# Split halves transposed by DMA, and second maxima subtracted by products, in a two-attention tower

**Profiler page.** How to read it: one execution, slowest core, us unless ns; L and a number is a source line. 1 busy time by engine, 2 the same in 40 slices (tenths; PEclk the granted TensorE clock), 3 DMA queues, 4 the chain that set the end, 5 groups by cost and what they waited for, 6 DMA issues and landing times. The chain is left out here.

```text
span 3199.0 us, 105150 instructions
## 1 busy us (share of the span) xinstructions
PE 2948.9 (92%) x43470; PEld 2052.6 (64%) x43470; DVE 2526.8 (79%) x4877; ACT 2029.7 (63%) x5004; POOL 1899.4 (59%) x1913
## 2 busy tenths in 40 slices
PE   3999999999999999999999999999999999999985
PEld 1566666666666666666666666666666666666663
DVE  3688888788878878888878878888878887888864
ACT  2456666666666666666666666666666666666654
POOL 2766656666656666656666656666656666656651
PEclk8999999999999999999999999999999999999987
DMA  2000001110101110101110101110101110001000
GB/s 82 15 28 27 28 21 34 35 33 27 34 14 35 34 33 27 33 15 34 35 33 27 32 17 33 35 33 27 34 15 34 34 33 27 26 23 33 28 27 27
DMA packets 98974, 96.35 MB, mean 30 GB/s; under 512 B 33985, under 2 KB 85442, under 8 KB 98498
## 3 DMA queue, kind: packets, MB, share of 16 engines
q1 hardware_dynamic: 86210, 56.06, 5.8%
q0 software_dynamic: 12288, 33.57, 3.6%
HBM read 39.20 MB, written 16.78 MB: 17 GB/s over the span
## 5 line engine op out<-in xcount | busy, mean ns | idle before, releaser
L503 ACT ACTIVATE f<-scores,bias 128x128 f32<-128x128 f32 x2048 | 592.3, 397 | 7.3 <-DVE bias L694 7.3
L376 POOL TENSOR_TENSOR e_lo<-e_f,e_hi 128x1024 f16<-128x1024 f32 x256 | 545.6, 2131 | 22.0
L539 ACT ACTIVATE e_f<-scores 128x1024 f32<-128x1024 f32 x256 | 262.2, 1024 | 389.5 <-PE scores L832 365.0
L362 POOL TENSOR_SCALAR_AFFINE_SELECT e_f<-e_f 128x1024 f32<-128x1024 f32 x256 | 282.0, 1102 | 262.9 <-ACT e_f L539 262.3
L473 ACT ACTIVATE q_hi<-ring,bias_qk 128x512 f16<-128x512 f32 x256 | 176.1, 688 | 412.9 <-PE ring L712 412.9
L712 PE MATMUL ring<-xT_hi,w_hi 128*128 128x512 f16 x1024 | 389.9, 381 | 50.3 <-DVE xT_lo L587 44.5
L712 PE MATMUL ring<-xT_lo,w_hi 128*128 128x512 f16 x1024 | 389.3, 380 | 0.0
L712 PE MATMUL ring<-xT_hi,w_lo 128*128 128x512 f16 x1024 | 388.9, 380 | 0.0
L689 DVE TENSOR_REDUCE neg_max<-scores 128x8 f32<-128x1024 f32 x256 | 312.3, 1220 | 52.9 <-PE scores L862 52.7
L653 DVE TENSOR_REDUCE sum<-f 128x8 f32<-128x1024 f32 x256 | 309.5, 1209 | 6.1 <-ACT f L503 6.1
L396 POOL TENSOR_TENSOR rstd<-rstd,pow_half 128x1 f32<-128x1 f32 x128 | 71.9, 562 | 407.7 <-DVE rstd L634 407.6
(11 more groups left out here) (155 smaller groups left out, 9187.9 us busy)
## 6 DMA issues: line engine op xcount, KB each, us to landing
k2p<-qk SPq DMA_DIRECT2D x1024, 16.0 KB, 1.9
h<-h SPq DMA_DIRECT2D x32, 512.0 KB, 3.8
out_dram<-y SPq DMA_DIRECT2D x32, 512.0 KB, 3.0
rows<-in_L_tok_weight_dram,idx POOLq DMA_INDIRECT x128
res<-in_L_tok_weight_dram,idx POOLq DMA_INDIRECT x128
q_hi<-in_L_attn_Wq_dram SPq DMA_DIRECT2D x1, 1024.0 KB
q_lo<-in_L_attn_Wk_dram SPq DMA_DIRECT2D x1, 1024.0 KB
k_hi<-in_L_attn_Wv_dram SPq DMA_DIRECT2D x1, 1024.0 KB
```

The source lines that it names most:

```text
L362: nc.gpsimd.affine_select(out=ef, in_=ef, compare_op=ALU.is_ge, fill=0.0, base=0, pattern=[[0, 2 * C4], [1, P]], channel_multiplier=-1).th ...
L376: nc.gpsimd.tensor_tensor(e_lo[:, w % 2].rearrange("p b c n -> p (b c n)"), e_f[:, w % 2].rearrange("p b c n -> p (b c n)"), e_hi[:, w % 2 ...
L503: ins = nc.scalar.activation(f[:, t % 2, c, h], EF[:, h // 4, h % 4 * P:(h % 4 + 1) * P], ACT.Exp, scale=SCALE2, bias=bias2[:, h:h + 1])
L539: nc.scalar.activation(e_f[:, w % 2].rearrange("p b c n -> p b (c n)"), AB[:], ACT.Exp, scale=SCALE1).then_inc(e_exp, 1)
```

**Timings so far.**

| what | value |
|---|---|
| time, median of 3 runs | 3196.4 us (3194.23 to 3200.13) |
| the profiled execution's own time | 3200.75 us, span 3199.0 us |
| TensorE busy | 2948.9 us (92%) |
| VectorE busy | 2526.8 us (79%) |
| ScalarE busy | 2029.7 us (63%) |
| GpSimd busy | 1899.4 us (59%) |
| mean granted TensorE clock | 0.984 of full speed |
| ScalarE: eviction of v, of o (128x512) | 622 ns, 627 ns |
| VectorE: remainder of o (128x512) | 681 ns |
| ScalarE: exponentials of the second attention | 592.3 us in 2,048 instructions |
| ScalarE: exponentials of the first attention (128x1024) | 262.2 us in 256 instructions |
| VectorE: maxima scaled into a bias | 140.9 us in 256 instructions |

**Task.**

```
h = weight[token_ids]
h = h + attn(layernorm(h))        # q, k, v = x @ W + b; softmax over a causal window of 64; out @ Wo + bo
h = h + ffn(layernorm(h))
...
def ffn(x):
    q, k, v = split_heads(x @ Wq), split_heads(x @ Wk), split_heads(x @ Wv)
    attn = softmax(einsum('bqd,bkd->bkq', q, k) / sqrt(D), axis=-1)
    z = l2_normalize(merge(einsum('bkq,bkv->bqv', attn, v)) @ Wo)
    return gelu(l2_normalize(z @ Wff), approximate=False)
```

**Change tried.** The three transposing jobs leave TensorE and the four PSUM banks. ScalarE and VectorE now split the untransposed values, in SBUF, into a high part and a remainder (`x_hi`/`x_lo`, `x2_hi`/`x2_lo`, `o_hi`/`o_lo`); SyncE's queue then transposes each of the two by a DMA from SBUF to SBUF. The split of xn moves to the front part of its step. `xT` gets two buffers; `x2` and the splits have one. The store of y and the copy of h2 to h3 now come at the end of their step on SyncE's queue, behind the k2p copies and the transposes. In the second attention the negated maxima become bfloat16 and are added to the scores in PSUM by two products with the identity at the end of the step (`less_max2`), and one exponential of 128x1024 without a bias, at the beginning of the next step, replaces eight of 128x128. The normed rows now overwrite the gathered ones.

```diff
-    FIRST = [["x2T", "k", "wo"], ["qk2", "k", "wf"]]
-    SECOND = [["z", "pv", "q", "v", "o"], ["v2", "pv", "q", "v", "o", "xT"]]
+    FIRST = [["x2T", "k", "wo"], ["qk2", "k", "xT", "wf"]]
+    SECOND = [["z", "pv", "q", "v", "o"], ["v2", "pv", "q", "v", "o"]]
...
+    TURNED = ("xT", "x2T", "o")
+
+    def banked(s, live, part):
+        return [job for job in jobs(s, live, part) if job[0] not in TURNED]
...
+                    for d, n in at("xT", s, live):
+
+                        if n == T // 2 - 1:
+                            b = (it - d) % 2
+                            sp.wait_ge(done["xT"], count(it, T // 2, d, T // 2))
+                            sp.sem_inc(sp_past, 1)
+                            ge(sp, made["v"], count(it, W, d, -W))
+                            sp.sem_inc(sp_past, 1)
+                            for xT, x in ((xT_hi, x_hi), (xT_lo, x_lo)):
+                                sp.dma_start_transpose(xT[:, b].rearrange("p t c n -> p (t c) n"),
+                                                       x[:].rearrange("p t n -> p (t n)")).then_inc(xT_in[b], 16)
+                    for d, t in at("x2T", s, live):
+                        sp.wait_ge(done["x2T"], count(it, T, d, t + 1))
+                        sp.sem_inc(sp_past, 1)
+                        ge(sp, made["v2"], count(it, T, d, t))
+                        sp.sem_inc(sp_past, 1)
+                        sp.dma_start_transpose(x2T_hi[:], x2_hi[:]).then_inc(x2T_in, 16)
+                        sp.dma_start_transpose(x2T_lo[:], x2_lo[:]).then_inc(x2T_in, 16)
+                    for d, n in at("o", s, live):
+
+                        e, t = n // T, n % T
+                        cs = slice(e * C4, (e + 1) * C4)
+                        sp.wait_ge(done["o"], count(it, W, d, n + 1))
+                        sp.sem_inc(sp_past, 1)
+                        ge(sp, made["wo"], count(it, T, d, t + 1 - T))
+                        sp.sem_inc(sp_past, 1)
+                        sp.dma_start_transpose(oT_hi[:, t, cs], o_hi[:]).then_inc(oT_in[t], 16)
+                        sp.dma_start_transpose(oT_lo[:, t, cs], o_lo[:]).then_inc(oT_in[t], 16)
...
+            def turned(it, kind, d, n):
+
+                if kind == "xT":
+                    act.wait_ge(xn_ok, count(it, T, d, 2 * n + 2))
+                    ge(act, xT_in[(it - d - 1) % 2], 32 * ((it - d + 1) // 2))
+                    nc.scalar.activation(x_hi[:, 2 * n:2 * n + 2], rows[:, 2 * n:2 * n + 2],
+                                         ACT.Copy).then_inc(high[kind], 1)
+                elif kind == "x2T":
+                    act.wait_ge(x2_ok, count(it, T, d, n + 1))
+                    ge(act, x2T_in, count(it, 32 * T, d, 32 * n))
+                    nc.scalar.activation(x2_hi[:], x2[:], ACT.Copy).then_inc(high[kind], 1)
+                else:
+
+                    e, t = n // T, n % T
+                    act.wait_ge(done["pv"], count(it, 2 * W, d, 2 * n + 2))
+                    ge(act, oT_in[(t - 1) % T], 64 * (it - d) + 32 * (e + (t > 0)))
+                    nc.scalar.activation(o_hi[:], o_f[:].rearrange("p a g d -> p (a g d)"),
+                                         ACT.Copy).then_inc(high[kind], 1)
...
-            def exp2(it, d, v, some):
+            def exp2(it, d, v):
 
                 t, c = v // 2, v % 2
-                act.wait_ge(m2_ok, count(it, W, d, v + 1))
+                act.wait_ge(s2_less, count(it, W, d, v + 1))
                 ge(act, made["z"], count(it, T, d, t - 1))
-                for h in some:
-                    ins = nc.scalar.activation(f[:, t % 2, c, h], EF[:, h // 4, h % 4 * P:(h % 4 + 1) * P], ACT.Exp,
-                                               scale=SCALE2, bias=bias2[:, h:h + 1])
-                ins.then_inc(f_exp, 1)
+                nc.scalar.activation(f[:, t % 2, c].rearrange("p (b m) n -> p b (m n)", b=2), EF[:], ACT.Exp,
+                                     scale=SCALE2).then_inc(f_exp, 2)
...
-                        exp2(it, d, v, range(4, 8))
+                        exp2(it, d, v)
...
-                        if kind == "v":
-                            for dd, v in at("s2", s, live):
-                                exp2(it, dd, v, range(0, 4))
...
-                    at_n = slice(2 * n * P, 2 * (n + 1) * P)
-                    nc.vector.tensor_tensor(xT_lo[:, :, at_n].rearrange("p c (t n) -> p t c n", t=2),
-                                            b.rearrange("p (t c n) -> p t c n", t=2, c=DC),
-                                            xT_hi[:, :, at_n].rearrange("p c (t n) -> p t c n", t=2),
+                    at_n = slice(2 * n, 2 * n + 2)
+                    nc.vector.tensor_tensor(x_lo[:, at_n], rows[:, at_n], x_hi[:, at_n],
                                             ALU.subtract).then_inc(done[kind], 1)
-                elif kind in ("x2T", "z"):
-                    lo, hi = (x2T_lo, x2T_hi) if kind == "x2T" else (zT_lo, zT_hi)
-                    nc.vector.tensor_tensor(lo[:].rearrange("p c n -> p (c n)"), b[:, 0:D],
-                                            hi[:].rearrange("p c n -> p (c n)"), ALU.subtract).then_inc(done[kind], 1)
+                elif kind == "x2T":
+                    nc.vector.tensor_tensor(x2_lo[:], x2[:], x2_hi[:], ALU.subtract).then_inc(done[kind], 1)
...
-                        nc.vector.tensor_reduce(out=neg_max2[:].rearrange("p (b c) -> p b c", b=2),
-                                                in_=EF[:].rearrange("p b (c n) -> p b c n", c=4),
-                                                op=ALU.max, axis=AX.X, negate=True).then_inc(m2_raw, 1)
-                        dve.wait_ge(m2_raw, count(it, W, d, v + 1))
-                        ge(dve, f_exp, count(it, 2 * W, d, 2 * v))
-                        nc.vector.tensor_scalar(bias2[:], neg_max2[:], SCALE2, None, ALU.mult).then_inc(m2_ok, 1)
+                        ge(dve, s2_less, count(it, W, d, v - 1))
+                        nc.vector.tensor_reduce(out=neg_max2[:, v % 2], in_=EF[:].rearrange("p b (c n) -> p b c n", c=4),
+                                                op=ALU.max, axis=AX.X, negate=True).then_inc(m2_ok, 1)
...
-                if kind == "xT":
-                    pe.wait_ge(xn_ok, count(it, T, d, 2 * n + 2))
-                    for a in range(2 * DC):
-                        t, c = 2 * n + a // DC, a % DC
-                        ins = TR(b[:, a * P:(a + 1) * P], xn[:, t, c * P:(c + 1) * P], ident[:])
-                elif kind in ("k", "q"):
+                if kind in ("k", "q"):
                     if kind == "k" and n == 0:
-                        pe.wait_ge(done["xT"], count(it, T // 2, d, T // 2))
-                    ins = product(b, weights(w1_hi, w1_lo, 1 if kind == "k" else 0, slice(n * P, (n + 1) * P)),
-                                  [(xT_hi[:, i], xT_lo[:, i]) for i in range(DC)])
+                        pe.wait_ge(xT_in[(it - d) % 2], 32 * ((it - d) // 2 + 1))
+                    ins = product(b.rearrange("p (t n) -> p t n", t=T), weights(w1_hi, w1_lo, 1 if kind == "k" else 0, slice(n * P, (n + 1) * P)),
+                                  [(xT_hi[:, (it - d) % 2, :, i], xT_lo[:, (it - d) % 2, :, i]) for i in range(DC)])
...
-                elif kind == "o":
-                    pe.wait_ge(done["pv"], count(it, 2 * W, d, 2 * n + 2))
-                    of = o_f[:].rearrange("p a g d -> p (a g d)")
-                    for c in range(C4):
-                        ins = TR(b[:, c * P:(c + 1) * P], of[:, c * P:(c + 1) * P], ident[:])
                 elif kind == "wo":
-                    pe.wait_ge(done["o"], count(it, W, d, T + n + 1))
+                    pe.wait_ge(oT_in[n], 64 * (it - d + 1))
...
-                elif kind == "x2T":
-                    pe.wait_ge(x2_ok, count(it, T, d, n + 1))
-                    for c in range(DC):
-                        ins = TR(b[:, c * P:(c + 1) * P], x2[:, n % 2, c * P:(c + 1) * P], ident[:])
                 elif kind == "qk2":
-                    pe.wait_ge(done["x2T"], count(it, T, d, n + 1))
+                    pe.wait_ge(x2T_in, count(it, 32 * T, d, 32 * (n + 1)))
...
+            def less_max2(it, d, v):
+
+                pe.wait_ge(m2_ok, count(it, W, d, v + 1))
+                for b in range(2):
+                    ins = MM(EF[:, b], ident_b[:], neg_max2[:, v % 2, b].unsqueeze(2).broadcast_to([P, 4, P]),
+                             start=False, stop=True, skip_group_check=True)
+                ins.then_inc(s2_less, 1)
...
+                    for d, v in second:
+                        less_max2(it, d, v)
```

More of the change, by code:

```diff
@@ L77, in live_in @@
         return [d for d in SPAN if 0 <= it - d < NG]
-    STEADY = [job for s in range(STEPS) for part in range(2) for job in jobs(s, SPAN, part)]
+    TURNED = ("xT", "x2T", "o")
+    def banked(s, live, part):
+        return [job for job in jobs(s, live, part) if job[0] not in TURNED]
```

(125 more changed lines are left out.)

5 lines of the change are left out of this document (removed).

**Effect.** New time over old: 1.0954, so slower.

The changed kernel takes 3504.88 us, median of 4 runs (3497.43 to 3506.5), against 3198.27 us (4 runs): a ratio of 1.0954, 95% interval 1.0932 to 1.0976. It is slower by 307 us. In the profiled execution the mean granted clock of TensorE is 0.936, where it was 0.984.

What follows compares the result with a forecast made beforehand. TensorE was taken to bound the kernel, busy 2,949 of 3,199 us. Saved 310 us, less 115 for products, 120 for the wait for o and 20 for xT, gives 55 us saved: 3,140 us, range 3,040 to 3,330.

Steps and rivals of the forecast that it cites:

- The work on TensorE: TensorE's order: transposes of o, x2 and xn leave, 215 us; 512 products for the second maxima come in, about 115 us.
- The waits that go: TensorE's waits: 15 us for o_f and 25 us before x2T go, and most of 64.6 us for k2p.
- The half of o that is needed a step later: Output product of tile 0, step 6: waits near 4 us in each of 32 groups, about 120 us.
- The wait for xT: First transposes issue after eight k2p copies: the 44.5 us wait stays as a DMA wait, perhaps 20 us longer.
- The clock: TensorE's clock behind its waits: the prediction has no term for it.
- The way to the other side: DMA transposes far below copy rate, 8 us or more a pair; both waits grow 4 us per group; about 3,330 us.

**Why the prediction was wrong.**

The prediction was 3,140 us and faster; the kernel took 3504.9 us, 9.5% more than before. **The main cause:** in each of the 32 groups two operands turned by DMA, the normed input xT and one half of the first attention's output o, reach TensorE late (323 us of waiting, where 60 us stood before), and TensorE's clock halves behind each of the two waits, which costs about 130 us more. Two steps of the prediction failed: it sized the wait for the first operand, xT, far too small, and it put the clock at nothing. With both operands brought in time (xT issued ahead of the copies into k2p on SyncE's queue, and one of a group's eight halves of o turned by TensorE again) the kernel took 3162 us, 1.1% less than before the change.

- **The work on TensorE: right in its net.** The prediction took 215 us of transposes out of TensorE's order and put 115 us of products for the maxima in, a net of 100 us. In the kernel with both operands in time, at the same mean granted clock (0.984 of full speed) as before the change, TensorE is busy for 2885.3 us instead of 2948.9 us, with 32 of 256 halves of o still on it. Those take about 0.6 us each (155.7 us for 256 before the change), so the whole is near 83 us. The two parts were not measured apart. The 115 us came from products said to start 0.21 us apart; the trace of the kernel before shows 0.22 us, which gives 113 us. With the second maxima put back as they were, the kernel took 3521 us: the loss is not theirs.
- **The waits that go: right.** The wait for the copies into k2p fell from 64.6 to 12.0 us. The store of y and the copy of h2 to h3 no longer stand ahead of them on SyncE's queue: worked out from the traces, 30 of the 128 sets of copies went out over 5 us after their source was ready before the change; in the changed kernel none took over 2.5 us.
- **The half of o that is needed a step later: right.** The product with Wo was to wait in each group for a half of o that is split and turned just before it: a pair of DMA transposes was put at 4 us and the wait at 4 us. In the trace the second transpose is issued 1.24 us after the first and lands 2.5 us later, 4.07 us pass in the mean from the end of the split to the product, and the wait is 139.8 / 32 = 4.4 us. One thing in it was not foreseen: the remainder o_lo takes 1.47 us in the mean, and 1.37 us in these 32 places, where 0.68 us was assumed.
- **The wait for xT: the step that failed.** The prediction saw that the transposes are issued behind eight k2p copies, and put this at 20 us more than the 44.5 us of before. It measured 183.5 us, 139 us more instead of 20. The time that eight copies take to issue was not counted, though it was the same before the change (5.65 us in one place of that trace). The copies take 5.9 us to issue while the split of xn lies ready; two transposes with 1.3 us of issue each and 3.3 us to land follow; TensorE idles 5.43 us in the group that was looked at. With the transposes of xT issued ahead of the copies, and nothing else changed, this wait was 47.3 us and the kernel took 3360 us; the pipeline step with the wait came back from 18.70 us to its 12.94 us of before.
- **The clock: put at nothing, the second step that failed.** The prediction priced a wait at its length and gave no reason for leaving the clock out. Each of these waits is followed by products at half clock: 0.50 in the 5.2 us behind the wait for o, and 449 us at half clock over the span where there were 102 us. With both waits filled by products whose results are overwritten, and nothing else changed, the mean clock was 0.988, where it was 0.936, and the kernel took 3393 us, 111 us less, although TensorE did 1,344 products more. The Trainium skill describes this in "TensorE: Matmul & The Clock Gate", section "HAM oscillation — how this bites in real kernels": when each round of a loop of matmuls waits long enough for a DMA, the engine starts each round at half clock. The traces agree: 0.50 and 0.57 behind the two waits of a group. The prediction did not weigh the page, by which a loss behind the 4 us of waiting per group that it forecast itself was to be considered.
- **The way to the other side: the right side for the wrong reason.** It was named as DMA transposes far below the rate of copies, 8 us or more a pair, with both waits 4 us longer, and 3,330 us. By its own terms it does not come to that: two times 4 us in 32 groups are 256 us, and from 3,140 us that is near 3,400 us. The transposes kept up: 128 KB land in 2.4 to 2.5 us, beside 1.9 us for a copy of 16 KB and 4.0 us for one of 512 KB. What made xT late was its place in the queue; what made the half of o late was that source and use lie one step apart.

The terms together, in us: about -83 for TensorE's work, -53 for k2p, -34 for the waits in front of the transposes that are gone, +139 for xT (20.9 of them once, at the start), +140 for o, +69 for longer waits for the second attention's scaled v (v2n) and for the first one's probabilities (7.8 to 45.5 and 20.3 to 51.1 us), which the prediction had at nothing too. That is +178; the measured +307 leaves some 130 us for the clock, an estimate by subtraction beside the 111 us that the filled waits gave back. The trace gives nearly the same: TensorE was busy at half clock for 318 us, and for 68 us before, and half of the difference is 125 us. What the longer waits for v2n and the probabilities come from was not tried; they are still there in the kernel that took 3162 us (50.6 and 77.1 us).

**What to carry to other kernels.**

When a job leaves the bottleneck engine for a DMA, count its new way from the last producer to the first use for the tightest of its instances, with every issue that stands ahead of it on the same queue at its issue time; here one of eight halves and one operand per group had a step or less, and they alone decided. Price an idle stretch of 4 to 5 us on TensorE as its length plus what follows it at half clock: here the second part was near half of the first (some 130 us beside 279 us of longer waits). Put the tight operand first in its queue, leave the few tight instances where they were, and move the rest; that turned 9.5% slower into 1.1% faster.

**What the runs showed of the hardware.**

- TensorE's clock was at 1.00 until it stood idle, for 4.3 and 5.4 us in the two waits looked at, then at 0.50 for about 5 us of work, then near 1.00 again (0.98 in the window behind the wait for o), twice in each group. Filling the idle time with products kept it at 1.00 in the windows looked at.
- A subtraction on VectorE with both inputs in SBUF was slower beside GpSimd. The same operation that took 681 ns reading PSUM takes 1469 ns in the mean reading SBUF, from 679 to 2545 ns. Worked out from the trace: the 28 that met no computing instruction of GpSimd took 0.687 us in the mean, the 128 that overlapped mostly with GpSimd's e_lo (two inputs, 2.16 us) took 1.775 us. Of these 128, 114 began while e_lo was running and ended 0.55 us after its end in the mean, 1.91 us after their own start; the other 14 began before e_lo and took 0.68 us, and e_lo then took 2.47 us instead of 2.13 us. VectorE's statistics of one SBUF input kept 0.41 us beside e_lo. The Trainium skill says so in "SBUF — State Buffer", section "Who interferes with whom": an instruction of VectorE with two SBUF inputs contends with one of GpSimd that reads SBUF, and the order of issue decides which of the two is blocked. The trace agrees, with the 114 and the 14; no run here took GpSimd's work away.
- On SyncE's queue a DMA transpose of 64 to 256 KB occupied 1.2 to 1.3 us of issue in the median (single ones up to 2.5 us), about twice the 0.59 us of a 16 KB copy. Transposes of 128 KB landed 2.4 to 2.5 us after their issue, those of 256 KB 3.3 us.
